# A transformer layer on one core: prologue reordered, V kept in two buffers, q and k projected in two halves

## The edit

In the prologue, a table load of ScalarE is provoked early, the split of the weights is done for q and k first and for V later, the first two tiles of rows get their variance and root separately, the fill of `ks` goes from VectorE to GpSimd, the loads of the indices go from ScalarE's queue to the end of the sync engine's first issues, and the last two quarters of q and k are stored from ScalarE's queue. Six V projections of the first batch come right after the last T of the prologue, and the other two in periods 4 and 6. `vaug` has two halves, so V of the next batch (job VN) is projected in periods 23 to 30, one tile each, and no V is left in periods 0 to 8 or 37 and 38 of later batches. Its rows per head have 17 columns instead of 32. A QK job runs as two halves of 256 columns, the second after the scores of the period's second unit.

```diff
-    EARLY_V = 2
+    START_V = 6
...
-        for t, p in zip(range(EARLY_V, RT), [0, 1, 3, 4, 6, 8], strict=True):
-            jobs[p].append(("V", t))
+        if not carry:
+            for t, p in zip(range(START_V, RT), [4, 6], strict=True):
+                jobs[p].append(("V", t))
...
-            jobs[p0 + 7].append(("V", 0))
-            jobs[p0 + 8].append(("V", 1))
+            for t in range(RT):
+                jobs[2 * NPER + 3 + t].append(("VN", t))
...
-    EARLY_JOBS = {1: ("V", 0), 2: ("V", 1)}
-    START_TURNS = turns(sum([pair_uses(0, f) for f in FIRST], []) + [("N", 0)]
-                        + sum([pair_uses(1, f) + ([EARLY_JOBS[f]] if f in EARLY_JOBS else []) for f in EARLY], []))
+    START_TURNS = turns([("V", t) for t in range(START_V)] + sum([pair_uses(0, f) for f in FIRST], [])
+                        + [("N", 0)] + sum([pair_uses(1, f) for f in EARLY], []))
...
-            vaug = sba("vaug", [P, RT, H, 32])
+            vaug = sba("vaug", [P, 2, RT, H, HD + 1])
...
+            full = (OC - 1) * P
+            for i, src in enumerate((gate_idx, up_idx)):
+                sp.dma_start(idx_gu[:, i, 0:OC - 1, :], src[0:full, :].rearrange("(c p) d -> p c d", p=P)).then_inc(idx_in, 16)
+                sp.dma_start(idx_gu[0:LAST, i, OC - 1, :], src[full:, :]).then_inc(idx_in, 16)
+            sp.dma_start(idx_down[:, :, :], down_idx.rearrange("(h p) n -> p h n", p=P)).then_inc(idx_in, 16)
...
-            parts_out((2, 3), 2)
+            sp.wait_ge(parts_ready, n(parts_ready, 2))
+            sp.wait_ge(late_stored, 2 * 16)
...
-            nc.gpsimd.memset(vaug[:, :, :, :].rearrange("p t h c -> p (t h c)"), 0.0).then_inc(pool_self, 1)
-            pool.wait_ge(pool_self, n(pool_self))
-            nc.gpsimd.memset(vaug[:, :, :, HD:HD + 1], 1.0).then_inc(vaug_made, 1)
-            roots_of_rows(RT)
+            roots_of_rows(2)
+            roots_of_rows(RT, 2)
+            nc.gpsimd.memset(ks_all[:, :, :, :].rearrange("p g h s -> p (g h s)").bitcast(F32), STEP_PAIR).then_inc(steps_made, 1)
+            for i in range(2):
+                last = nc.gpsimd.memset(vaug[:, i, :, :, HD:HD + 1], 1.0)
+            last.then_inc(vaug_made, 1)
...
-            full = (OC - 1) * P
-            act.wait_ge(x_first[RT // 2 - 1], 16)
-            for i, src in enumerate((gate_idx, up_idx)):
-                act.dma_start(idx_gu[:, i, 0:OC - 1, :], src[0:full, :].rearrange("(c p) d -> p c d", p=P)).then_inc(idx_in, 16)
-                act.dma_start(idx_gu[0:LAST, i, OC - 1, :], src[full:, :]).then_inc(idx_in, 16)
-            act.dma_start(idx_down[:, :, :], down_idx.rearrange("(h p) n -> p h n", p=P)).then_inc(idx_in, 16)
+            act.wait_ge(ones_made, 1)
+            nc.scalar.copy(warm[:, :], ones[:, 0:1])
             act.wait_ge(weights_in, 16)
-            nc.scalar.copy(wqh[:, :, :], w_stage).then_inc(w_hi, 1)
+            nc.scalar.copy(wqh[:, :, 0:2 * D], w_stage[:, :, 0:2 * D]).then_inc(w_hi, 1)
             act.wait_ge(made, 1)
             for kind, t in STEPS:
                 if kind == "X":
                     x_part(t)
                 elif kind == "QK":
+                    if t == 0:
+                        nc.scalar.copy(wqh[:, :, 2 * D:], w_stage[:, :, 2 * D:]).then_inc(w_hi, 1)
                     if t >= 2:
                         act.wait_ge(qkraw_free, t - 1)
                     qk_part(t)
                 elif kind == "T":
                     t_part(t)
+                    if t >= RT - 2:
+                        i = t - 4
+                        act.wait_ge(parts_ready, i + 1)
+                        cols = slice(i * S // 4, (i + 1) * S // 4)
+                        act.dma_start(parts_dram[:, :, :, cols].rearrange("i a p s -> p i a s"),
+                                      parts[:, :, :, cols]).then_inc(late_stored, 16)
+            act.wait_ge(vaug_made, 1)
+            banks.turns = START_TURNS
+            for t in range(START_V):
+                v_part("V", t, 0)
...
-            for i in range(RT // 2):
+            for i in range(RT // 2 - 1):
                 batch_stats(i, True)
+            norm_tile(0)
+            norm_tile(1)
+            batch_stats(RT // 2 - 1, True)
+            nc.vector.memset(ov[:, :], 0.0).then_inc(ov_made, 1)
...
-            nc.vector.tensor_tensor(wql[:, :, :], w_stage, wqh[:, :, :].bitcast(F32), ALU.subtract).then_inc(w_cut, 1)
+            nc.vector.tensor_tensor(wql[:, :, 0:2 * D], w_stage[:, :, 0:2 * D], wqh[:, :, 0:2 * D].bitcast(F32),
+                                    ALU.subtract).then_inc(w_cut, 1)
...
-                        nc.vector.memset(ks_all[:, :, :, :].rearrange("p g h s -> p (g h s)").bitcast(F32), STEP_PAIR).then_inc(steps_made, 1)
+                        dve.wait_ge(w_hi, n(w_hi))
+                        nc.vector.tensor_tensor(wql[:, :, 2 * D:], w_stage[:, :, 2 * D:], wqh[:, :, 2 * D:].bitcast(F32),
+                                                ALU.subtract).then_inc(w_cut, 1)
...
-            def queries(t):
-                evacuated("X", t)
-                project("QK", t)
+            def queries(t, halves=(0, 1)):
+                if 0 in halves:
+                    evacuated("X", t)
+                    take("QK", t)
+                m = RING[reads["QK", t][0]]
+                terms = [(k, xh, wh) for k in range(KD) for xh, wh in ((1, 1), (1, 0), (0, 1))]
+                for half in halves:
+                    cols = slice(half * D, (half + 1) * D)
+                    nc.tensor.matmul(m[:, cols], ones[:, :], bias[:, cols], start=True, stop=False)
+                    for i, (k, xh, wh) in enumerate(terms):
+                        last = nc.tensor.matmul(m[:, cols], (xTh if xh else xTl)[:, t // TC, k, t % TC * P:(t % TC + 1) * P],
+                                                (wqh if wh else wql)[:, k, cols], start=False, stop=i == len(terms) - 1)
+                        if half == 0 and i == 0:
+                            last.then_inc(xn_free, 1)
+                if 1 in halves:
+                    last.then_inc(misc_act, 1)
...
+            pe.wait_ge(w_cut, 2)
+            for t in range(START_V):
+                project("V", t)
...
+                        queries(job[1], (0,))
...
-                        last = nc.tensor.matmul(ov[32 * h:32 * (h + 1), QC - w:QC],
-                                                vaug[:, kt, g * GH + h, :], probs[:, u % NPROBS, h % 2 * HP + h // 2, 0:w],
+                        last = nc.tensor.matmul(ov[32 * h:32 * h + HD + 1, QC - w:QC],
+                                                vaug[:, b % 2, kt, g * GH + h, :], probs[:, u % NPROBS, h % 2 * HP + h // 2, 0:w],
...
+                    for job in jobs[p]:
+                        if job[0] == "QK":
+                            queries(job[1], (1,))
...
-                    evacuated("V", EARLY_V - 1)
+                    evacuated("VN", RT - 1)
...
```

More of the change, by code:

```diff
@@ L258, in layer_kernel @@
         minus_half = sb("minus_half", [P, RT])
+        warm = sb("warm", [P, 1])
         ss = sb("ss", [P, 2, 2])
@@ L340, in layer_kernel @@
         weights_in, wout_in = sem("weights_in"), sem("wout_in")
-        w_hi, w_cut = sem("w_hi"), sem("w_cut")
+        w_hi, w_cut, ones_made, late_stored = sem("w_hi"), sem("w_cut"), sem("ones_made"), sem("late_stored")
         later_made, tables_made, qkraw_free = sem("later_made"), sem("tables_made"), sem("qkraw_free")
@@ L344, in layer_kernel @@
         bias_cut_ready, bias_placed, made = sem("bias_cut_ready"), sem("bias_placed"), sem("made")
-        vaug_made = sem("vaug_made")
+        vaug_made, ov_made = sem("vaug_made"), sem("ov_made")
         idx_in, idx_read, idx_padded = sem("idx_in"), sem("idx_read"), sem("idx_padded")
@@ L567, in _, with roots_of_rows @@
             pool.drain().then_inc(made, 1)
-            def roots_of_rows(m):
+            def roots_of_rows(m, first=0):
                 pool.wait_ge(var_ready, n(var_ready))
-                nc.gpsimd.tensor_tensor(rstd[:, 0:m], var[:, 0:m], minus_half[:, 0:m], ALU.pow).then_inc(rstd_ready, 1)
+                nc.gpsimd.tensor_tensor(rstd[:, first:m], var[:, first:m], minus_half[:, first:m],
+                                        ALU.pow).then_inc(rstd_ready, 1)
             def roots_of_qk(t):
@@ L646, in x_part, with v_part @@
                                m[:, 0:D].rearrange("p (k r) -> p k r", k=KD)).then_inc(high_ready, 1)
-            def v_part(t):
+            def v_part(kind, t, half):
                 act.wait_ge(misc_act, n(misc_act))
-                k, m = banks.of("V", t)
-                nc.scalar.copy(vaug[:, t, :, 0:HD],
+                k, m = banks.of(kind, t)
+                nc.scalar.copy(vaug[:, half, t, :, 0:HD],
                                m[:, 0:D].rearrange("p (h c) -> p h c", h=H)).then_inc(bank_free[k], 1)
@@ L690, in _ @@
                     t_part(t)
+                    if t >= RT - 2:
[8 more added lines that the diff above has]
```

(44 more changed lines are left out.)

## The computation

```python
# x (4, 1024, 256) f32, 16 heads of 16; q_ln_w and k_ln_w scale the normed q and k
qkv = layernorm(x) @ w_qkv + b_qkv
q, k, v = jnp.split(qkv, 3, axis=-1)
q, k = rmsnorm(q, q_ln_w), rmsnorm(k, k_ln_w)            # over all 256 columns
scores = jnp.einsum('bhqd,bhkd->bhqk', heads(q), heads(k)) / sqrt(16)
probs = softmax(where(causal, scores, min_val))
x = x + merge(jnp.einsum('bhqk,bhkd->bhqd', probs, heads(v))) @ w_out + b_out
n = layernorm(x)                                          # feed-forward, weights by table
gate, up = n @ lut[gate_idx].T, n @ lut[up_idx].T         # 688 rows each, 16 table values
x = x + (silu(gate) * up) @ lut[down_idx].T
```

## The kernel as it stood

| | before |
|---|---|
| median of 3 runs | 850.34 us (850.27 to 853.0) |
| the profiled execution, its own time | 852.51 us |
| its span | 850.7 us |
| TensorE, VectorE busy | 729.7 us (86%), 731.3 us (86%) |
| ScalarE, GpSimd busy | 525.6 us (62%), 244.1 us (29%) |
| mean granted clock of TensorE | 0.968 of full speed |

### One profiled run, no edit

How to read it: one execution, slowest core, us unless ns; L and a number is a source line. 1 busy time by engine, 2 the same in 40 slices (tenths; PEclk the granted TensorE clock), 3 DMA queues, 4 the chain that set the end, 5 groups by cost and what they waited for, 6 DMA issues and landing times.

```text
span 850.7 us, 19871 instructions
## 1 busy us (share of the span) xinstructions
PE 729.7 (86%) x7341; PEld 421.5 (50%) x7366; DVE 731.3 (86%) x2198; ACT 525.6 (62%) x1054; POOL 244.1 (29%) x246
## 2 busy tenths in 40 slices
PE   3755888888989888898988889998879899999998
PEld 2522554433545444355544435643435566666665
DVE  7778889999998999998899999889973777777775
ACT  2621688888667878876888787788887222222221
POOL 5510344444443545433544543200000000000000
PEclk9955799999999999999999999999999999999999
DMA  6253001123140012224000222400002011111100
GB/s 212 56 139 95 11 3 32 46 64 89 52 126 2 27 51 64 80 62 119 9 26 27 67 76 83 121 10 3 2 15 75 13 50 50 50 50 50 50 26 25
DMA packets 52667, 46.94 MB, mean 55 GB/s; under 512 B 6774, under 2 KB 46297, under 8 KB 52572
## 3 DMA queue, kind: packets, MB, share of 16 engines
q1 hardware_dynamic: 50572, 43.37, 18.0%
q10 hardware_dynamic: 2000, 2.31, 0.9%
HBM read 28.61 MB, written 16.78 MB: 53 GB/s over the span
## 4 chain that ended last, share of the span: by engine, by line
PE 42%; DVE 35%; ACT 12%; DMA 4%; issue 3%; SPq 1%; ACTq 1%; POOL 0%; DVEq 0%; POOLq 0%
DVE maxj L879 12%; DVE mfull L883 10%; PE sc L1343 9%; ACT probs L764 9%; PE mx L1488 8%; PE mx L1207 5%; PE ov L1429 5%; DVE picked L1124 4%; PE mx L1343 4%; PE sc L1259 3%; PE mx L1232 3%; DMA xin<-in_L_attn_x_dram 2%; PE sc L1254 1%; PE mx L1399 1%; DVE parts L864 1%
## 5 line engine op out<-in xcount | busy, mean ns | idle before, releaser
L764 ACT ACTIVATE probs<-sc,escale 128x512 f32<-128x512 f32 (+1 forms) x640 | 378.9, 649 | 67.5 <-PE sc L1259 57.0
L627 POOL TENSOR_TENSOR wlook<-wlook,picked 128x484 f32<-128x484 f32 x144 | 177.9, 1242 | 247.0 <-DVE picked L1124 246.5
L879 DVE CUSTOM_DVE_ANT_0 maxj<-mx,causal 128x128 bf16<-128x128 f32 (+3 forms) x512 | 219.3, 485 | 11.6 <-PE mx L1232 9.8
L883 DVE TENSOR_REDUCE mfull<-mx 128x1 f32<-128x512 f32 x256 | 162.3, 683 | 18.1 <-PE mx L1232 17.6
L1429 PE MATMUL ov<-probs,vaug 128*32 128x256 f32 (+1 forms) x2560 | 162.9, 368 | 0.0
L1232 PE MATMUL mx<-ks,qs 48*128 48x512 f16 (+3 forms) x768 | 116.7, 340 | 47.5 <-DVE mfull L883 18.8
L1259 PE MATMUL sc<-qs,ks 50*128 50x256 f16 (+1 forms) x1280 | 118.5, 263 | 29.2 <-ACT probs L764 28.5
L1429 PEld LDWEIGHTS ov<-probs,vaug 128*32 128x32 f32 x2560 | 65.7, 110 | 67.4 <-issue 41.2
L572 POOL TENSOR_TENSOR rstd<-var,minus_half 128x4 f32<-128x4 f32 (+1 forms) x12 | 15.4, 1284 | 280.4 <-DVE var L819 280.4
L1259 PEld LDWEIGHTS sc<-qs,ks 50*128 50x128 f16 x1280 | 47.4, 95 | 86.5 <-ACT probs L764 69.7
L718 ACT ACTIVATE probs<-sc,gate_scale 128x512 f32<-128x512 f32 x40 | 27.5, 687 | 81.0 <-PE mx L1343 45.6
(11 more groups left out here) (156 smaller groups left out, 1231.6 us busy)
## 6 DMA issues: line engine op xcount, KB each, us to landing
parts_scratch<-parts SPq DMA_DIRECT2D x16, 512.0 KB, 3.2
qs<-parts_scratch SPq DMA_DIRECT2D x90, 64.0 KB, 2.3
ks<-parts_scratch SPq DMA_DIRECT2D x90, 64.0 KB, 2.2
xres<-in_L_attn_x_dram SPq DMA_DIRECT2D x32, 128.0 KB, 2.2
x_scratch<-x2t SPq DMA_DIRECT2D x32, 128.0 KB, 1.7
xin<-x_scratch SPq DMA_DIRECT2D x8, 512.0 KB, 4.1
out_dram<-x2t SPq DMA_DIRECT2D x32, 128.0 KB, 1.8
xin<-in_L_attn_x_dram SPq DMA_DIRECT2D x3, 1024.0 KB, 7.2
```

Of the source, the lines that this page charges most:

```text
L627: nc.gpsimd.tensor_tensor(w, w, picked[:, step % 2, 0:LW], ALU.add).then_inc(picked_free, 1)
L764: nc.scalar.activation(probs[:, u % NPROBS, par * HP:(par + 1) * HP, 0:w], sc_bank(u, par)[:, :, 0:w], ACT.Exp, scale=escale[:, 0:1]).then ...
L879: last = nc.vector.tensor_tensor_reduce(out=maxj[:, k, col:col + w], in0=src, in1=causal[:, BANK - w:], scale=1.0, scalar=LEAST, op0=ALU.a ...
L883: last = nc.vector.reduce_max(mfull[:, at], src, AX_X)
```

## Forecast, written ahead of the run

A serial chain of waits was taken to bound the start, VectorE the attention groups, TensorE the last batch. Gains of 8 + 2 + 3 + 1 = 14 us, 13 expected, gave 837 us, range 829 to 845.

## Timing with the edit

Slower: a run takes 3.8% more time than it did.

The changed kernel takes 883.35 us (880.77 to 887.78, four runs) against 851.35 us of the kernel before on the same chips: ratio 1.038, 95% interval 1.0355 to 1.0404. It is slower by 32 us; 13 us faster had been forecast.

What follows compares the result with a forecast made beforehand.

Steps and rivals of the forecast that it cites:

- The failed step: Attention groups: q and k halves keep the same columns and let scores go between them; nothing to 1 us gained per batch.
- The start: Prologue up to the first attention group: a shorter serial chain of waits, part of 10 us lost again; 8 us gained.
- The table load and the fill of `ks` on VectorE: Prologue: 1.28 and 3.47 us leave the chain; about 0.6 us comes back as the second half of the weight split.
- The late store: Prologue: from ScalarE's queue, the last two quarters of q and k need not wait behind reload issues; up to 5 us.
- The six V projections: Prologue: they fall into TensorE's wait for the reload; two of 1.28 us each leave the stretch after it.
- V moved out of the first group: Attention groups: fewer V projections gain 2 us in batch one, 3 us in the last; middle handovers net 0 to 1 each.
- The strongest way named for a slower kernel: Third and fourth groups: 24 V projections each delay VectorE's maxima 0.7 us, 17 us in all, giving 854 us; slower 0.04.

## Looking back

### Why the prediction was wrong

**Main cause.** The kernel got 32 us slower (883.35 against 851.35 us) because the second half of each of 24 q and k projections stands on TensorE behind the scores and the fills of the period's second unit. Scores wait for ScalarE's last exponential, fills for VectorE to free a PSUM bank, and TensorE runs its queue in order. With only this part put into the old kernel it took 884.3 us; with the halves put back together in the changed kernel it took 848.3 us. With the second half behind the scores but ahead of the fills it took 860.1 us, so standing behind the scores costs 12 us, and standing behind the fills as well another 23 us.

The Trainium skill, TensorE: Matmul & The Clock Gate, section "The mechanism", says that matmuls start and end strictly in program order. The trace agrees: the fill waited until 311.00, and the second half, whose operands were ready when the first half ran at 308.87, started at 311.32.

**The failed step: the halves were counted as nothing to 1 us of gain per batch.** The argument was that the columns are the same and scores can go between the halves. That the columns are the same held: with the halves together, the second groups take 41.9 us against 41.4 to 42.0 us before. That scores can go between overlooked what the second half then waits for, and who waits for it. The time from a projection's first matmul to its last went from 1.75 us to 3.19 us on average. ScalarE takes the projection in order right after its exponentials and cannot start the next ones until it has come; its wait for it grew from 28.7 to 65.3 us. The projection keeps one of four ring banks, for 4.6 us in place of 3.1 us, and VectorE, 94% busy in the second group of batch two before and 78% now, ran out of scores to take maxima of. In place of a gain of up to 3 us stood a loss of 35 us against the same kernel with the halves together (33 us where the halves alone were put into the old kernel).

**How the loss is passed on is settled in part.** With TensorE's order kept but ScalarE taking the projection one unit later, the kernel took 873.1 us; with the ring of four PSUM banks also passing over a projection's bank once, 863.6 us. So 10 us came back by ScalarE's later place and 9 us by the bank; the first is a net figure, as ScalarE's later place also holds the bank for longer (5.1 us instead of 4.6 us). With both, 15 us above the halves together remain. ScalarE's wait had largely moved: for scores, attention output and projection together it waited 156.6 us in the changed kernel, 142.4 us with its later place, 140.0 us with both, and 118.5 us with the halves together. That points to TensorE's order itself, as scores and output stand behind the second half there; no run isolates it, and VectorE's rms norm, which comes later too when ScalarE takes the projection later, stays a rival for a part.

**The start: 8 us of gain were counted, 2 us of loss were measured** (first exponential at 83.5 instead of 81.5 us). These terms were mis-sized.
- The table load and the fill of `ks` on VectorE (1.28 and 3.47 us) were taken as nearly whole gains. The last tile of q and k was done 1.5 us earlier (VectorE's last `parts` write ends the loop; it starts at 42.40 instead of 43.88), and 1.2 us of that was there ahead of the fill's old place (VectorE's `xTl` of the first two tiles starts at 13.66 instead of 14.85). So taking the fill off VectorE gave little. Where the fill had stood, VectorE now idles 2.10 us until 19.37, waiting for ScalarE's `xTh`; the fill had run beside work that bounds the loop as well.
- The late store was counted with up to 5 us and went out 2.7 us earlier, at 43.14 instead of 45.83. Nothing of that reached the fills, as ScalarE issues half of the reload of `ks` only behind its six V tiles, at 51.33 instead of 51.12.
- The six V projections were counted as free. The rounding of the output weights moved on ScalarE behind the six V tiles, and VectorE, which needs it ahead of its tables and first maxima, stood 9.1 us. The first maxima started at 55.44 instead of 48.97. TensorE itself was not idle for long enough either: its first fills, behind V now, start at 51.16, where they had started at 48.33. What waited behind V was not looked at.
- With the halves together and the output weights rounded before V, the first exponential came at 79.9 us, and the kernel took 846.1 us. So even then the start gains 1.6 us, not 8: the first maxima come at 50.66, as TensorE is behind V, and the fills wait until 56.17 for the reload of `ks`, which ScalarE still issues behind V (from 50.40).

**V moved out of the first group: near the forecast, and small.** With the halves together, the first group of the first batch took 43.2 instead of 45.4 us and the last batch 2.7 us less in its first group (30.35 against 33.02), where 2 and 3 us were forecast. In the middle batches the first groups gained 0.3 and 0.8 us; V in the third and fourth groups cost 1.7 us in each third and gave 1.7 us back in each fourth. The strongest way named for a slower kernel, V holding banks in those groups at 0.7 us a tile, did not happen: the kernel got slower by another way.

### What to carry to other kernels

When a piece of work is split so that something can go between its parts, the price is not in the parts but in what stands between them: list every wait of the instructions that the second part is put behind, and every engine that takes the result in a fixed order. By this reasoning work may go between halves if it waits for nothing that the other engines have still to deliver; no run here had such work between them. Work put into an engine's idle time must be followed on all engines that touch it; here V filled TensorE's gap and pushed back a 0.62 us rounding on ScalarE, for which VectorE stood 9.1 us, and a reload that took away the gain of an earlier store.

### What the runs showed of the hardware

A projection of 512 columns costs nearly the same in two parts of 256, 1.80 us from its first matmul to its last against 1.75 us: the matmuls start 0.12 us apart at full clock with 256 columns and 0.23 us apart with 512.

A norm on VectorE (128x256, float32, SBUF to SBUF) took four times as long while GpSimd filled `ks`. The timeline of the changed kernel, first GpSimd's rows:

```profile
12.54 3.51 POOL L593 MEMSET ks<- 128x4096 f32 x1
15.98 0.55 POOL L595 MEMSET vaug<- 128x128 f32 x2
```

then VectorE's:

```profile
15.02 1.66 DVE L840 TENSOR_SCALAR xn<-xin,mv,rstd 128x256 f32<-128x256 f32 x1 [0.62 <-PE mx L1249]
...
19.71 0.40 DVE L840 TENSOR_SCALAR xn<-xin,mv,rstd 128x256 f32<-128x256 f32 x1
```

The norm ends at 16.68, just after GpSimd's fills end at 16.53, and it takes 1.66 us in the trace of every run with this prologue. The Trainium skill, SBUF — State Buffer, section "SBUF: two separate sides", describes a pair of ports that VectorE and GpSimd share: of a GpSimd instruction and a VectorE instruction in a mode that uses two ports, the one that starts first holds the pair for its whole length, and the other blocks fully. The trace agrees with such a block, with 1.66 us in place of 0.40 us; that the norm runs in that mode, no run here shows. Not every instruction is held up: VectorE's split of 1024 columns of weights took 1.16 us beside the same fill, and 1536 columns had taken 1.76 us in the kernel before, with no fill beside them. Moving a fill to GpSimd is thus not always free for VectorE.
